# Zeroing and filling in a fused decoder layer: which engine writes the zeros, and in which step

## The chip, the cores and the metric

The kernel runs on one core of one Trainium2 chip. The metric is the device time of one execution in microseconds, lower is better. The kernel before took 576.67 us (median of 3 runs, 576.56 to 577.96). The profile shown here is of one further execution, which took 577.62 us.

## The reference

One decoder layer over x of shape (16, 64, 256), all in float32, in three parts, each with a residual and a layer norm behind it:

```
qkv = silu(x @ w_qkv)                      # 16 batches of 64 rows, 16 heads of 128
o   = lightning_attention(q, k, v, slope)  # (q k^T * decay) v, causal, in each batch; a decay for each head
o   = sigmoid(x @ w_gate) * rmsnorm(o)
x   = layernorm(x + o @ w_out)
x   = layernorm(x + cross_attention(x, ctx, ctx) @ Wc.T + bc)   # 16 heads of 16, 4 key/value groups of ctx
x   = layernorm(x + experts(x))            # router picks 2 of 8 experts for each row,
                                           # expert: (silu(x @ w1.T) * (x @ w3.T)) @ w2.T, 256 -> 704 -> 256
```

The 1024 rows are held as 8 tiles of 128, two batches in each.

## The kernel before

**The attention loop.** 16 heads in 8 pairs, two halves of 512 rows, makes 32 steps, n = 0 to 31. A pair is four steps, s = 0 to 3. In each step TensorE (PE) projects q, k and the gate for one head and one half (three groups of matmuls on split operands), makes the scores of the step before and applies them to v. In s = 0 and s = 1 it also makes v, and the output product of the pair before (`ps_y`, L1275). So steps with s = 0 or 1 are long and steps with s = 2 or 3 short.

**The experts' weights** are split into a high and a low part beside this loop, in 30 chunks of 128 x 1162. Chunk c goes through four places: SyncE (SP) loads it to `wf_raw` (L346); ScalarE (ACT) makes the high part `wf_h` at the end of its step c + 2 (L538); VectorE (DVE) makes the low part `wf_l` in step c + 3 (L913); SP stores both to HBM (`wf_hi` L351, `wf_lo` L357). There are two buffers, so chunk c + 2 may be loaded only when `wf_l` of chunk c is made. ACT runs its instructions in order: while `wf_h` waits for its chunk, the next step's `qT`, `kT` and `v` wait behind it, and PE needs their banks.

**SP's queue** is one list of DMAs, in the order of the code. In step n (`step_loads`) it issues the attention weights of later pairs, the low part of chunk n - 3 (it waits for DVE's `wf_l` of this step), the load of chunk n - 1, then what `cross_loads` and the fills add, then the high part of chunk n - 2. What is added in a step therefore stands behind that step's chunk load and ahead of the next one's.

**The tables and fills that the change touches:**
- `acc` (1 MB, sums of the output products): filled with zeros by a DMA from the tile `zero` before the loop (L443); DVE adds every product to it (`add_out`, L883).
- `k_all` (2 MB) and `v_all` (1.06 MB), the keys and values of the cross attention with zeros around them: zeroed by two DMAs in step 6 (L374, L377).
- keys: 16 loads of 64 KB from `ctxT` (L390), two in each of the steps 8 to 15. Context rows: two loads in step 7 (L382).
- `x_sorted` (8 MB in HBM, rows sorted by expert): eight fills of 1 MB (`fill_x`, L363), in the even steps 16 to 30. The routing scatters rows into it after the loop.
- `y_sorted` (3 MB, the experts' results): three fills (`fill_y`, L368) in steps 19, 23 and 27. ACT waits for them before it loads the first tile.
- `x_rows` is loaded in step 16, the weights `wc`, `wg` and `bc` of the cross part in step 17.

GpSimd (POOL) adds the squares of the attention's output in each step (`add_squares`, L705, as a loop over pairs) and has no other work there.

**After the loop** come the cross attention with the routing, the loads of the first three experts on SP's queue (L453), the experts' tiles, and the gathering of their results.

Of the kernel before, what the change touches and what calls it, by code (L numbers as in the profile page):

```python
# [19 lines left out]
P = 128  # L20
# [33 lines left out]
def decoder_layer(nc, d):  # L54
    with ExitStack() as ctx:
# [6 lines left out]
        def sem(name):  # L62
            return ctx.enter_context(nc.semaphore(name))
# [165 lines left out]
        s_decay = sem("decay_made")  # L229
        s_zero = sem("sums_zeroed")  # L230
        s_hi = sem("hi_made")
# [102 lines left out]
        def _(sp):  # L334
# [36 lines left out]
            def cross_loads(n):  # L371

                if n == 6:
                    sp.dma_start(k_all[:, :, :, :].rearrange("p b f n -> p b (f n)"),  # L374
                                 zero[:, None, :].to_broadcast([P, BATCHES, 2 * P])).then_inc(s_kz, 16)
                    v_flat = v_all[:, :, :, :].rearrange("p b g n -> p (b g n)")
                    sp.dma_start(v_flat.rearrange("p (c n) -> p c n", n=P),  # L377
                                 zero[:, None, 0:P].to_broadcast([P, BATCHES * GROUPS * VW // P, P])
                                 ).then_inc(s_vz, 16)
                if n == 7:  # L380
                    for hh in range(2):
                        sp.dma_start(ctx_rows[hh * SEQ:(hh + 1) * SEQ, :, :],  # L382
                                     d["ctx"].rearrange("(b t) d -> t b d", t=SEQ)).then_inc(s_cl, 16)
                if 8 <= n < 16:
                    r, hh = (n - 8) // 2, n % 2
                    if n == 8:
                        sp.wait_ge(s_kz, 16)
                    for f in range(2):
                        p0, g = r * ROWS + hh * HD, 2 * f + r // 2
                        sp.dma_start(k_all[p0:p0 + HD, :, f, hh * SEQ:(hh + 1) * SEQ],  # L390
                                     d["ctxT"][g * HD:(g + 1) * HD, :].rearrange("d (b t) -> d b t", t=SEQ)
                                     ).then_inc(s_kl, 16)
                if n == 16:
                    sp.dma_start(x_rows[:, :, :], d["x"].rearrange("(t p) n -> p t n", p=P)).then_inc(s_xr, 16)
                if n == 17:
                    sp.dma_start(wc[:, :, :], d["wcT"].rearrange("(k p) n -> p k n", p=P)).then_inc(s_wl, 16)
                    sp.dma_start(wg[:, :, :], d["wgT"].rearrange("(k p) n -> p k n", p=P)).then_inc(s_wl, 16)
                    sp.dma_start(bc[:, :], d["bc"].to_broadcast([P, HID])).then_inc(s_wl, 16)

            def step_loads(n):  # L400
# [19 lines left out]
                cross_loads(n)  # L420
                if n >= 16 and n % 2 == 0:
                    fill_x((n - 16) // 2)
                if n in (19, 23, 27):
                    t0 = 2 * (n - 19)
                    fill_y(t0, t0 + 8)
                if c >= 0:
# [13 lines left out]
            load_wa(1, 0)  # L440
            load_chunk(0)
            sp.wait_ge(s_zt, 1)
            sp.dma_start(acc[:, :, :], zero[:, None, :].to_broadcast([P, TT, HID])).then_inc(s_zero, 16)  # L443
            load_chunk(1)
            for n in range(STEPS):
# [19 lines left out]
            for e in range(SLOTS):  # L465
                load_expert(e)
            sp.wait_ge(s_tab, 1)
            for e in range(SLOTS, E):
# [13 lines left out]
        def _(act):  # L482
# [67 lines left out]

            act.wait_ge(s_vz, 18)
            act.wait_ge(s_cl, 32)
# [58 lines left out]

            act.wait_ge(s_yz, 48)
            act.wait_ge(s_row, 1)
# [15 lines left out]
            def expert_stage(i, par, h, t, y):  # L629
# [21 lines left out]
                if y:  # L651
                    act.wait_ge(s_yr, i)
                    act.dma_start(y_sorted[bass.ds((i - 1) * P, P), :], y_rows[nxt][:, :]).then_inc(s_yst[nxt], 16)
                if h:
# [12 lines left out]
        def _(pool):  # L667
# [38 lines left out]

            for s in range(4):
                add_squares(s, s)
            with pool.Fori(1, PAIRS) as it:
                for s in range(4):  # L710
                    add_squares(4 * it + s, s)
            pool.wait_ge(s_vz, 16)
            for hh in range(2):
                nc.gpsimd.memset(v_all[hh * SEQ:(hh + 1) * SEQ, :, :, 2 * HD + hh:2 * HD + hh + 1], 1.0
                                 ).then_inc(s_vz, 1)
                pool.wait_ge(s_vz, 17 + hh)

# [83 lines left out]
        def _(dve):  # L801
# [76 lines left out]
            def add_out(i, c):  # L878

                for b in range(2):  # L880
                    dve.wait_ge(s_y[b], 2 * i + c + 1)
                    part = acc[:, TH * c + 2 * b:TH * c + 2 * b + 2, :].rearrange("p t n -> p (t n)")
                    nc.vector.tensor_tensor(part, part, ps_y[b][:, :], ALU.add).then_inc(s_ya[b], 1)  # L883

            def step(it, s, first):
# [14 lines left out]
                if s < 2 and not first:  # L900
                    if isinstance(it, int) and it == 1 and s == 0:
                        dve.wait_ge(s_zero, 16)
                    add_out(it - 1, s)
# [647 lines left out]
```

## Time and profile before

| | |
|---|---|
| median of 3 runs | 576.67 us |
| profiled execution: time / span | 577.62 us / 575.9 us |
| PE busy | 517.7 us (90% of the span) |
| DVE, ACT, POOL busy | 316.6, 224.9, 111.0 us |
| DMA on the queue of SP | 120.62 MB, 60.4% of 16 engines' span |
| chain that ended last | PE 63%, DMA 12%, DVE 10%, issue 6%, SPq 3%, ACT 3% |

The page gives busy times, the span in 40 slices, the DMA queues, the chain of waits that ended last and the costliest groups of instructions. In the chain each piece stands with the time at which it started and how long it was; a DMA counts from its issue to its landing. In a timeline the brackets say how long the engine was idle before an instruction and what ended that. "SPq" is SP issuing a DMA; an issue that takes much longer than the usual 0.4 us is one that could not be handed on at once.

### The profile page before, as it was taken

To read this page: it belongs to the slowest core of one execution; us is meant where nothing else is said; L and a number is where in the kernel's file an instruction comes from. 1 tells how busy PE (TensorE), PEld (TensorE's weight loads), DVE (VectorE), ACT (ScalarE), POOL (GpSimd) and SP (SyncE) were. 2 spreads that over 40 slices of the span, in tenths; PEclk is the share of its full clock that TensorE was granted. 3 is DMA by queue.
4 is the path that set the end of the run, shared out by engine and by line. 5 is a ranking of instruction groups with operands and counts; after the bars stand their busy time and mean duration, and the time that the engine had idled before them with its cause. 6 is when DMAs were issued, how large, how long until landed. Compare 5 with 4: busy or idle time off the path is not lost.

```text
span 575.9 us, 11647 instructions
## 1 busy us (share of the span) xinstructions
PE 517.7 (90%) x4024; PEld 461.5 (80%) x4025; DVE 316.6 (55%) x622; ACT 224.9 (39%) x405; POOL 111.0 (19%) x159
## 2 busy tenths in 40 slices
PE   7999997999899999999979798987899999999920
PEld 7889886888798887988868577775899999999920
DVE  5374671774937648467464687646243333333346
ACT  4454543453544545455442564511222222222200
POOL 2010210110202102021022445661000000000164
PEclk9999997999999999999988999997899999999985
DMA  6437599787979989979791888111019585981133
GB/s 217 178 110 223 201 321 335 230 282 210 302 228 370 372 299 295 375 269 369 246 361 49 311 307 328 41 62 55 10 38 347 180 327 222 346 336 47 42 104 123
DMA packets 61052, 130.57 MB, mean 227 GB/s; under 512 B 11488, under 2 KB 35680, under 8 KB 61024
## 3 DMA queue, kind: packets, MB, share of 16 engines
q1 hardware_dynamic: 53440, 120.62, 60.4%
q10 hardware_dynamic: 6048, 5.38, 2.8%
q0 software_dynamic: 1536, 4.20, 2.3%
q8 instruction: 17, 0.28, 0.2%
q14 instruction: 11, 0.09, 0.0%
HBM read 72.92 MB, written 53.00 MB: 219 GB/s over the span
## 4 chain that ended last, share of the span: by engine, by line
PE 63%; DMA 12%; DVE 10%; issue 6%; SPq 3%; ACT 3%; POOL 1%; DVEq 0%; POOLq 0%; ACTq 0%
PE ps_qkgv L1223 16%; PE ps_qkgv L1472 10%; PE ps_y L1275 8%; PE ps_qkgv L1235 7%; PE ps_y L1491 5%; DMA wf_raw<-in_wf 4%; DMA w_l<-wf_lo 4%; PE ps_o L1260 4%; DVE wf_l L913 2%; DMA w_h<-wf_hi 2%; PE ps_s L1249 2%; SPq L453 2%; PE ps_y L1360 2%; PE ps_y L1207 1%; PE ps_y L1392 1%
## 5 line engine op out<-in xcount | busy, mean ns | idle before, releaser
L705 POOL TENSOR_TENSOR sq_acc<-sq_acc,o_sq 128x512 f32<-128x512 f32 x30 | 44.8, 1492 | 229.9 <-ACT o_sq L525 219.8
L1223 PE MATMUL ps_qkgv<-xh,w_l 128*128 128x512 f32 x192 | 66.3, 426 | 0.0
L1223 PE MATMUL ps_qkgv<-xh,w_h 128*128 128x512 f32 x192 | 59.6, 392 | 1.3 <-ACT w_h L487 1.3
L1223 PE MATMUL ps_qkgv<-xl,w_h 128*128 128x512 f32 x192 | 60.2, 395 | 0.0
L913 DVE TENSOR_TENSOR wf_l<-wf_raw,wf_h 128x1162 fp32r<-128x1162 f32 x30 | 55.1, 1837 | 0.0
L866 DVE SCALAR_TENSOR_TENSOR go<-tg,ps_o 128x512 f32<-128x512 f32 x32 | 22.0, 688 | 56.4 <-issue 32.5
L538 ACT ACTIVATE wf_h<-wf_raw 128x1162 fp32r<-128x1162 f32 x30 | 35.3, 1176 | 33.0 <-DMA wf_raw<-in_wf 32.8
L1158 DVE TENSOR_TENSOR hid<-act_h,ps_qkgv 128x352 f32<-128x352 f32 x40 | 20.9, 521 | 47.5 <-ACT act_h L643 47.5
L1472 PE MATMUL ps_qkgv<-w_l,xt_h 128*128 x160 | 41.5, 341 | 5.7 <-DVE xt_l L1162 2.2
L883 DVE TENSOR_TENSOR acc<-acc,ps_y 128x512 f32<-128x512 f32 x32 | 21.9, 688 | 44.1 <-PE ps_y L1275 44.1
L1223 PEld LDWEIGHTS ps_qkgv<-xh,w_h 128*128 128x128 f32 x192 | 36.1, 188 | 9.7 <-ACT w_h L487 1.5
L1223 PEld LDWEIGHTS ps_qkgv<-xl,w_h 128*128 128x128 f32 x192 | 36.4, 189 | 8.3
L1472 PE MATMUL ps_qkgv<-w_h,xt_l 128*128 x160 | 39.5, 329 | 0.0
L643 ACT ACTIVATE act_h<-ps_qkgv 128x352 f32<-128x352 f32 x40 | 18.6, 465 | 53.2 <-PE ps_qkgv L1472 53.2
L1472 PE MATMUL ps_qkgv<-w_h,xt_h 128*128 x160 | 39.3, 327 | 0.0
L1260 PEld LDWEIGHTS ps_o<-pT,v 128*128 128x128 f32 x256 | 32.8, 196 | 5.5 <-DVE pT L859 4.6
L1260 PE MATMUL ps_o<-pT,v 128*128 128x128 f32 x256 | 35.2, 282 | 2.0 <-DVE pT L859 2.0
L1472 PEld LDWEIGHTS ps_qkgv<-w_l,xt_h 128*128 128x128 f32 x160 | 28.1, 193 | 9.7 <-issue 9.6
L1223 PEld LDWEIGHTS ps_qkgv<-xh,w_l 128*128 128x128 f32 x192 | 30.6, 191 | 3.6 <-DVE w_l L836 0.2
L859 DVE TENSOR_TENSOR pT<-ps_s,decay 128x512 f32<-128x512 f32 x32 | 21.9, 686 | 20.3 <-PE ps_s L1249 20.0
L658 ACT ACTIVATE hidT_h<-ps_s 128x512 fp32r<-128x512 f32 x20 | 12.0, 598 | 53.2 <-PE ps_o L1503 53.2
L525 ACT ACTIVATE o_sq<-ps_o 128x512 f32<-128x512 f32 x31 | 18.6, 599 | 34.2 <-DVE go L866 34.2
(221 smaller groups left out, 1123.8 us busy)
## 6 DMA issues: line engine op xcount, KB each, us to landing
wf_raw<-in_wf SPq DMA_DIRECT2D x30, 581.0 KB, 6.0
wf_hi<-wf_h SPq DMA_DIRECT2D x30, 581.0 KB, 7.4
wf_lo<-wf_l SPq DMA_DIRECT2D x30, 581.0 KB, 3.5
w_h<-wf_hi SPq DMA_DIRECT2D x32, 544.0 KB, 5.7
w_l<-wf_lo SPq DMA_DIRECT2D x32, 544.0 KB, 9.1
x_sorted<-zero SPq DMA_DIRECT2D x8, 1024.0 KB, 8.0
w_raw<-in_wa SPq DMA_DIRECT2D x16, 384.0 KB, 6.7
y_sorted<-zero SPq DMA_DIRECT2D x3, 1024.0 KB, 9.0
```

The costliest lines, as they stand in the source:

```text
L538: nc.scalar.activation(wf_h[par][:, :], wf_raw[par][:, :], ACT.Copy).then_inc(s_wfh, 1)
L705: nc.gpsimd.tensor_tensor(half, half, o_sq[s % 2][:, :], ALU.add).then_inc(s_sqa, 1)
L859: nc.vector.tensor_tensor(pT[s % 2][:, :].rearrange("p (j i) -> p j i", j=TH), ps_s[:, :].rearrange("p (j i) -> p j i", j=TH), head.to_bro ...
L866: nc.vector.scalar_tensor_tensor(out=go[s % 2][:, :], in0=tg[s % 2][:, :], scalar=1.0, in1=ps_o[:, :], op0=ALU.add, op1=ALU.mult).then_inc ...
L883: nc.vector.tensor_tensor(part, part, ps_y[b][:, :], ALU.add).then_inc(s_ya[b], 1)
L913: nc.vector.tensor_tensor(wf_l[par][:, :], wf_raw[par][:, :], wf_h[par][:, :], ALU.subtract).then_inc(s_wfl, 1)
L1223: ins = mm(bank[:, :], w[:, k, which, :], x[:, k, toks], start=(i == 0), stop=(i == len(passes) - 1))
L1235: ins = mm(ps_v[:, 2 * j * D:2 * (j + 1) * D], x[:, k, t0:t0 + P], w[:, k, :], start=(i == 0), stop=(i == len(passes) - 1))
L1260: ins = mm(ps_o[:, t], v_sb[c][:, j, a, :], pT[s % 2][:, t], start=True, stop=True)
L1275: ins = mm(ps_y[b][:, t * HID:(t + 1) * HID], g[:, t0:t0 + P], w[:, a, :], start=(n == 0), stop=(n == len(passes) - 1))
L1472: ins = mm(sc_all[:, 2 * c + g, 0:HB], x[par][:, k, :], w[:, bass.ds(at, 1), col:col + HB].rearrange("p a n -> p (a n)"), start=(n == 0), ...
L1491: ins = mm(ps_x[:, 0:HID], x[nxt][:, k, :], w[:, bass.ds(at1, 1), col:col + HID].rearrange("p a n -> p (a n)"), start=(n == 0), stop=(n == ...
```

## The change

The zeros of `acc` are no longer needed: the first output product of each bank is copied, not added. `k_all` is zeroed by POOL in eight pieces of 128 x 512, one behind `add_squares` of steps 0 to 7; `v_all` in four pieces of 128 x 544 in steps 8 to 11; the POOL loop is written out. The fills of `x_sorted` stand in steps 1, 2, 3, 4, 5, 7, 11 and 15; the fills of `y_sorted` behind the loads of the first three experts, and ACT waits for them before its first store of results. The context rows are loaded in step 8, the keys one in each of the steps 10 to 25, `x_rows` in step 26 and the cross part's weights in step 27.

```diff
--- before.py
+++ after.py
@@ -227,7 +227,6 @@
         s_arg = sem("decay_arg")
         s_exp = sem("decay_exp")
         s_decay = sem("decay_made")
-        s_zero = sem("sums_zeroed")
         s_hi = sem("hi_made")
         s_wasp = [sem(f"w{a}_split") for a in range(2)]
         s_wvsp = sem("wv_split")
@@ -370,32 +369,26 @@
             def cross_loads(n):
-                if n == 6:
-                    sp.dma_start(k_all[:, :, :, :].rearrange("p b f n -> p b (f n)"),
-                                 zero[:, None, :].to_broadcast([P, BATCHES, 2 * P])).then_inc(s_kz, 16)
-                    v_flat = v_all[:, :, :, :].rearrange("p b g n -> p (b g n)")
-                    sp.dma_start(v_flat.rearrange("p (c n) -> p c n", n=P),
-                                 zero[:, None, 0:P].to_broadcast([P, BATCHES * GROUPS * VW // P, P])
-                                 ).then_inc(s_vz, 16)
-                if n == 7:
+                if n == 8:
                     for hh in range(2):
                         sp.dma_start(ctx_rows[hh * SEQ:(hh + 1) * SEQ, :, :],
                                      d["ctx"].rearrange("(b t) d -> t b d", t=SEQ)).then_inc(s_cl, 16)
-                if 8 <= n < 16:
-                    r, hh = (n - 8) // 2, n % 2
-                    if n == 8:
-                        sp.wait_ge(s_kz, 16)
-                    for f in range(2):
-                        p0, g = r * ROWS + hh * HD, 2 * f + r // 2
-                        sp.dma_start(k_all[p0:p0 + HD, :, f, hh * SEQ:(hh + 1) * SEQ],
-                                     d["ctxT"][g * HD:(g + 1) * HD, :].rearrange("d (b t) -> d b t", t=SEQ)
-                                     ).then_inc(s_kl, 16)
-                if n == 16:
+                if 10 <= n < 26:
+                    r, hh, f = (n - 10) // 4, (n - 10) // 2 % 2, n % 2
+                    if n == 10:
+                        sp.wait_ge(s_kz, 8)
+                    p0, g = r * ROWS + hh * HD, 2 * f + r // 2
+                    sp.dma_start(k_all[p0:p0 + HD, :, f, hh * SEQ:(hh + 1) * SEQ],
+                                 d["ctxT"][g * HD:(g + 1) * HD, :].rearrange("d (b t) -> d b t", t=SEQ)
+                                 ).then_inc(s_kl, 16)
+                if n == 26:
                     sp.dma_start(x_rows[:, :, :], d["x"].rearrange("(t p) n -> p t n", p=P)).then_inc(s_xr, 16)
-                if n == 17:
+                if n == 27:
                     sp.dma_start(wc[:, :, :], d["wcT"].rearrange("(k p) n -> p k n", p=P)).then_inc(s_wl, 16)
                     sp.dma_start(wg[:, :, :], d["wgT"].rearrange("(k p) n -> p k n", p=P)).then_inc(s_wl, 16)
                     sp.dma_start(bc[:, :], d["bc"].to_broadcast([P, HID])).then_inc(s_wl, 16)
+
+            FILL_STEPS = (1, 2, 3, 4, 5, 7, 11, 15)
             def step_loads(n):
@@ -418,11 +411,8 @@
                     if c + 1 < CHUNKS:
                         load_chunk(c + 1)
                 cross_loads(n)
-                if n >= 16 and n % 2 == 0:
-                    fill_x((n - 16) // 2)
-                if n in (19, 23, 27):
-                    t0 = 2 * (n - 19)
-                    fill_y(t0, t0 + 8)
+                if n in FILL_STEPS:
+                    fill_x(FILL_STEPS.index(n))
                 if c >= 0:
                     store_high(c)
@@ -439,9 +429,8 @@
             sp.wait_ge(s_wasp[0], 1)
             load_wa(1, 0)
             load_chunk(0)
+            load_chunk(1)
             sp.wait_ge(s_zt, 1)
-            sp.dma_start(acc[:, :, :], zero[:, None, :].to_broadcast([P, TT, HID])).then_inc(s_zero, 16)
-            load_chunk(1)
             for n in range(STEPS):
                 step_loads(n)
             store_low(CHUNKS - 1)
@@ -464,6 +453,8 @@
                 sp.wait_ge(s_y[b], 2 * PAIRS)
             for e in range(SLOTS):
                 load_expert(e)
+            for t0 in range(0, MAX_TILES + 1, 8):
+                fill_y(t0, t0 + 8)
             sp.wait_ge(s_tab, 1)
             for e in range(SLOTS, E):
@@ -548,7 +539,7 @@
             nc.scalar.activation(o_sq[(STEPS - 1) % 2][:, :], ps_o[:, :], ACT.Square).then_inc(s_sq, 1)
             high(3)
-            act.wait_ge(s_vz, 18)
+            act.wait_ge(s_vz, 6)
             act.wait_ge(s_cl, 32)
             for hh in range(2):
                 rows = slice(hh * SEQ, (hh + 1) * SEQ)
@@ -609,7 +600,6 @@
                     nc.scalar.activation(x2T[:, :, :].rearrange("p k t -> p (k t)"),
                                          ps_s[:, 0:HID], ACT.Copy).then_inc(s_x2T, 1)
-            act.wait_ge(s_yz, 48)
             act.wait_ge(s_row, 1)
             def load_tile(r, par):
@@ -650,6 +640,8 @@
                                          ).then_inc(s_tH, 1)
                 if y:
                     act.wait_ge(s_yr, i)
+                    if isinstance(i, int) and i == 1:
+                        act.wait_ge(s_yz, 48)
                     act.dma_start(y_sorted[bass.ds((i - 1) * P, P), :], y_rows[nxt][:, :]).then_inc(s_yst[nxt], 16)
                 if h:
                     act.wait_ge(s_ht, i + 1)
@@ -704,16 +696,19 @@
                 pool.wait_ge(s_sqa, n - 1)
                 nc.gpsimd.tensor_tensor(half, half, o_sq[s % 2][:, :], ALU.add).then_inc(s_sqa, 1)
-            for s in range(4):
-                add_squares(s, s)
-            with pool.Fori(1, PAIRS) as it:
-                for s in range(4):
-                    add_squares(4 * it + s, s)
-            pool.wait_ge(s_vz, 16)
+            v_flat = v_all[:, :, :, :].rearrange("p b g n -> p (b g n)")
+            VQ = BATCHES * GROUPS * VW // 4
+            for n in range(STEPS):
+                add_squares(n, n % 4)
+                if n < 8:
+                    nc.gpsimd.memset(k_all[:, 2 * n:2 * n + 2, :, :], 0.0).then_inc(s_kz, 1)
+                elif n < 12:
+                    nc.gpsimd.memset(v_flat[:, (n - 8) * VQ:(n - 7) * VQ], 0.0).then_inc(s_vz, 1)
+            pool.wait_ge(s_vz, 4)
             for hh in range(2):
                 nc.gpsimd.memset(v_all[hh * SEQ:(hh + 1) * SEQ, :, :, 2 * HD + hh:2 * HD + hh + 1], 1.0
                                  ).then_inc(s_vz, 1)
-                pool.wait_ge(s_vz, 17 + hh)
+                pool.wait_ge(s_vz, 5 + hh)
             def inv_root(out, var, eps_ready, done, count, eps):
@@ -880,7 +875,10 @@
                 for b in range(2):
                     dve.wait_ge(s_y[b], 2 * i + c + 1)
                     part = acc[:, TH * c + 2 * b:TH * c + 2 * b + 2, :].rearrange("p t n -> p (t n)")
-                    nc.vector.tensor_tensor(part, part, ps_y[b][:, :], ALU.add).then_inc(s_ya[b], 1)
+                    if isinstance(i, int) and i == 0:
+                        nc.vector.tensor_copy(part, ps_y[b][:, :]).then_inc(s_ya[b], 1)
+                    else:
+                        nc.vector.tensor_tensor(part, part, ps_y[b][:, :], ALU.add).then_inc(s_ya[b], 1)
             def step(it, s, first):
                 n = 4 * it + s
@@ -898,8 +896,6 @@
                         dve.wait_ge(s_y[1], 2 * it - 1 + s - 1)
                     gate(n - 1, (s - 1) % 4)
                 if s < 2 and not first:
-                    if isinstance(it, int) and it == 1 and s == 0:
-                        dve.wait_ge(s_zero, 16)
                     add_out(it - 1, s)
             def chunk_low(it, s):
```

On SP's queue before, steps 5 to 7 of the attention loop. A step is its low part (`wf_lo`), its chunk load (`wf_raw`), what is added, and its high part (`wf_hi`); `k_all` and `v_all` are the tables of the cross attention:

```order
L357 DMA wf_lo<-wf_l 128x1162
L346 DMA wf_raw<-in_wf 128x1162
L351 DMA wf_hi<-wf_h 128x1162
L357 DMA wf_lo<-wf_l 128x1162
L346 DMA wf_raw<-in_wf 128x1162
L374 DMA k_all<-zero 128x16x256
L377 DMA v_all<-zero 128x17x128
L351 DMA wf_hi<-wf_h 128x1162
L336 DMA w_raw<-in_wa 128x768
L357 DMA wf_lo<-wf_l 128x1162
L346 DMA wf_raw<-in_wf 128x1162
L382 DMA ctx_rows<-in_ctx 64x16x64 x2
```

The same place on SP's queue now, from step 5 to the fill of step 7:

```order
L356 DMA wf_lo<-wf_l 128x1162
L345 DMA wf_raw<-in_wf 128x1162
L362 DMA x_sorted<-zero 1024x1x256
L350 DMA wf_hi<-wf_h 128x1162
L356 DMA wf_lo<-wf_l 128x1162
L345 DMA wf_raw<-in_wf 128x1162
L350 DMA wf_hi<-wf_h 128x1162
L335 DMA w_raw<-in_wa 128x768
L356 DMA wf_lo<-wf_l 128x1162
L345 DMA wf_raw<-in_wf 128x1162
L362 DMA x_sorted<-zero 1024x1x256
L350 DMA wf_hi<-wf_h 128x1162
```

Step 6 has lost its two table DMAs; steps 5 and 7 have got a fill of 1 MB each, and the context rows have gone on to step 8.

On POOL, `add_squares` of steps 7 to 9 now, with the pieces of the tables behind each (before, the additions follow each other with nothing between them):

```order
L697 TENSOR_TENSOR sq_acc<-sq_acc,o_sq 128x512
L704 MEMSET k_all 128x512
L697 TENSOR_TENSOR sq_acc<-sq_acc,o_sq 128x512
L706 MEMSET v_all 128x544
L697 TENSOR_TENSOR sq_acc<-sq_acc,o_sq 128x512
L706 MEMSET v_all 128x544
```

Each memset stands behind an addition and ahead of the next step's.

## Rows read from the trace of the kernel before

**Rows 1.** First line of the page: the profiled execution.

```profile
span 575.9 us, 11647 instructions
```

**Rows 2.** Chain of waits, attention loop: start us, length us, what it is.

```profile
58.27 2.88 PE ps_y L1275 x24
...
70.64 5.36 DMA wf_raw<-in_wf
...
77.21 5.49 SPq L351
...
84.51 6.72 DMA wf_raw<-in_wf
...
100.25 2.87 PE ps_y L1275 x24
...
135.88 2.88 PE ps_y L1275 x24
...
172.78 2.88 PE ps_y L1275 x24
...
209.28 2.88 PE ps_y L1275 x24
...
244.91 2.88 PE ps_y L1275 x24
...
280.39 2.88 PE ps_y L1275 x24
```

**Rows 3.** Timeline of ACT: start, length, instruction, idle before and its releaser.

```profile
76.02 1.18 ACT L538 ACTIVATE wf_h<-wf_raw 128x1162 fp32r<-128x1162 f32 x1 [1.60 <-DMA wf_raw<-in_wf]
...
91.41 1.17 ACT L538 ACTIVATE wf_h<-wf_raw 128x1162 fp32r<-128x1162 f32 x1 [8.15 <-DMA wf_raw<-in_wf]
...
155.03 1.18 ACT L538 ACTIVATE wf_h<-wf_raw 128x1162 fp32r<-128x1162 f32 x1 [3.01 <-DMA wf_raw<-in_wf]
...
191.52 1.18 ACT L538 ACTIVATE wf_h<-wf_raw 128x1162 fp32r<-128x1162 f32 x1 [2.60 <-DMA wf_raw<-in_wf]
...
262.58 1.17 ACT L538 ACTIVATE wf_h<-wf_raw 128x1162 fp32r<-128x1162 f32 x1 [1.53 <-DMA wf_raw<-in_wf]
...
395.67 0.87 ACTq L616 DMA_DIRECT2D z<-x_sorted  x2
```

**Rows 4.** Timeline of SP's queue, steps 5 and 6.

```profile
63.18 0.33 SPq L357 DMA_DIRECT2D wf_lo<-wf_l  x1
...
70.27 0.33 SPq L357 DMA_DIRECT2D wf_lo<-wf_l  x1
...
72.07 4.15 SPq L377 DMA_DIRECT2D v_all<-zero  x1
```

**Rows 5.** Stretches: busy time of five engines, PE clock, DMA share, GB/s.

```profile
20.00:32.00 12.00, 12.00 (x86) 10.39 (x85) 3.83 (x6) 5.05 (x9) 0.61 (x1) 1.00 0.12 44
...
92.00:104.00 12.00, 10.39 (x55) 9.80 (x56) 2.22 (x4) 5.42 (x9) 1.29 (x1) 0.72 0.96 301
...
188.00:200.00 12.00, 11.24 (x87) 9.94 (x86) 8.05 (x12) 6.10 (x11) 2.81 (x2) 1.00 1.02 381
...
356.00:368.00 12.00, 11.70 (x187) 10.07 (x188) 8.49 (x28) 5.72 (x13) 8.13 (x17) 1.00 0.22 79
```

**Rows 6.** Timelines of POOL and DVE, and one line of POOL: busy, mean ns.

```profile
67.79 2.45 DVE L913 TENSOR_TENSOR wf_l<-wf_raw,wf_h 128x1162 fp32r<-128x1162 f32 x1
...
306.86 1.27 POOL L705 TENSOR_TENSOR sq_acc<-sq_acc,o_sq 128x512 f32<-128x512 f32 x1 [10.16 <-ACT o_sq L548]
...
308.06 0.50 POOL L714 MEMSET v_all<- 64x64 f32 x2
...
307.33 1.34 DVE L875 TENSOR_TENSOR go_l<-go,go_h 128x512 fp32r<-128x512 f32 x1 [1.18 <-ACT go_h L506]
...
308.60 1.36 DVE L913 TENSOR_TENSOR wf_l<-wf_raw,wf_h 128x1162 fp32r<-128x1162 f32 x1
...
L680 POOL MEMSET zero<- 128x256 f32 x1 | 0.3, 316 | 0.0
```

## The prediction

> **What bounds the kernel now.** I read the chain of waits first, then the timelines of the engines that it names, then stretches for the DMA rate and the clock. The profiled execution took 577.62 us, 1.7 us more than its span [rows 1], and lies 0.95 us above the median of the runs shown, 576.67 us. In the attention loop the chain runs through PE, and it gives a ruler: the output product of every second step of a pair (24 matmuls at L1275) starts at 58.27, 100.25, 135.88, 172.78, 209.28, 244.91 and 280.39 us [rows 2]. The differences are six pairs' worth of loop: A 41.98, B 35.63, C 36.90, D 36.50, E 35.63, F 35.48 us, 222.1 in all. The work is the same in each, so what a pair takes over 35.48 is loss: 6.50, 0.15, 1.42, 1.02, 0.15, 0, together 9.24 us. That is what a change of transfers in this loop can win back there. A holds steps 6 to 9, B 10 to 13, C 14 to 17, D 18 to 21, E 22 to 25, F 26 to 29.
>
> The loss in A has a visible cause. Inside it the chain leaves PE and becomes a chunk load from 70.64, SP stuck from 77.21 for 5.49 us in issuing a store, and the next chunk load, 84.51 to 91.23 [rows 2]. SP is stuck because step 6 put 3.1 MB of table zeros on its queue: issuing the zeros of `v_all` took 4.15 us where a store took 0.33 [rows 4]. ACT then waited 8.15 us for the chunk [rows 3], with `qT` and `v` of the next step behind it, and PE ran out of work. PE pays twice: in 92 to 104 us its granted clock is 0.72 on average [rows 5], which is 12 x 0.28 / 0.5 = 6.7 us at the lower of its two levels (1.2 instead of 2.4 GHz), right behind that idle time.
>
> The smaller losses show in ACT as well. In the second short step of a pair its wait for the chunk was 3.01 us in C, 2.60 in D and 1.53 in F [rows 3]; over F's, that is 1.48 and 1.07, against losses of 1.42 and 1.02. So about 1.5 us of this wait is covered, and what it is longer goes to PE one for one. The load that ends this wait is the one that SP issues in the first short step.
>
> **The change part by part.** I take 381 GB/s, the busiest stretch [rows 5], as what the queue moves: a fill of 1.05 MB is 2.75 us of queue.
>
> *The zeros of the tables leave step 6.* The 3.15 MB were 8.3 us of queue; SP no longer sticks. Step 7's chunk load then goes out right behind DVE's `wf_l`, as in pairs B to F, where step 8's wait costs nothing. A goes from 41.98 to 35.5: 6.5 us won, clock included, since PE has no long idle time before it.
>
> *A fill in step 5* is new and is the one that stands badly: SP's steps 5 and 6 begin only 7.1 us apart (63.18 and 70.27) [rows 4]. Low part, chunk, fill and high part are 2.83 MB or 7.4 us, so step 6's load finds up to a little queue still ahead of it, and it is the load whose lateness PE feels. I take 0.5 us; the bounds are 0 and the whole fill, 2.75. So A: 36.0.
>
> *Fills in steps 1 and 2* go out with DMAs nearly idle (44 GB/s in 20 to 32 us) [rows 5]: nothing. *In steps 3, 4, 7, 11 and 15* they stand behind that step's chunk load, with a long step before SP's next one: the next load's ACT wait is in a long step, where PE has the most cover. Nothing. Without that cover it would be 2.75 each, which is a rival below.
>
> *The fills leave steps 16 to 30 and the `y_sorted` fills 19, 23, 27; `x_rows` and the cross weights leave 16 and 17.* E and F have such fills at the same places as D and lose 0.15 and 0, so fills alone were nearly free there; D's 1.02 I lay to the cross weights of step 17 ahead of step 18's load. They now stand in step 27, where the next load is a long step's. D wins up to 1.02.
>
> *The keys* go from two a step in steps 8 to 15 to one a step in 10 to 25. C's loss, 1.42, lies in the steps with two keys; B, also with two, lost 0.15. For one key a step I bound the loss of a pair from 0 to 0.7 (half of C) and take 0.35 in C, D and E, 0.1 in B. So B 35.6, C, D and E 35.85 each, F 35.5.
>
> *Memsets on POOL.* 256 columns took 0.316 us [rows 6], so 512 or 544 take at most 0.67; twelve of them, 8 us on an engine that is busy for a fifth of the span. The question is DVE. `wf_l` takes 1.36 us, but 2.45 when POOL's addition of squares runs at its start [rows 6]: one waits for the other. With a memset it looks otherwise: `go_l` (two operands) started at 307.33 with an addition running until 308.13 and ended at 308.68, 0.55 behind it, while two memsets ran from 308.06 to 308.56 [rows 6]. It waited for the addition and not for the memsets. I take 0; bounds 0 and 0.67 for each of the four in steps 6, 7, 10 and 11. The Trainium skill (SBUF — State Buffer, "Who interferes with whom") says the same: a VectorE instruction with two SBUF inputs contends with a GpSimd instruction that reads SBUF, not with one that only writes it. Its page GPSIMD Engine Reference ("Key points") names contention with two SBUF inputs without that exception; by that sentence the memsets would cost, as in the first rival.
>
> *The zeros of `acc`* left a queue nobody waited on, and four additions become copies of the same tile: 0, at most a few tenths either way in steps 4 and 5, where DVE waits for PE.
>
> *The `y_sorted` fills behind the third expert's loads*: 3.15 MB, 8.3 us, into a stretch with 79 GB/s (356 to 368 us) [rows 5]. They run beside POOL's scatters; ACT's first tile load is issued only at 395.67 [rows 3], and SP's next instruction behind the fills waits for tables of the routing. 0. If the cover went, the tile load would be late by what the fills push the last scatter.
>
> **Sum.** After the change A to F are 36.0 + 35.6 + 3 x 35.85 + 35.5 = 214.65 us, against 222.1: 7.45 won. On the profiled time that is 577.62 - 7.45 = 570.2; on the median, 576.67 - 7.45 = 569.2 us.
>
> **Rivals.**
> 1. *The memsets hold DVE up.* For it: the 2.45 us `wf_l` beside POOL's addition. Against it: the `go_l` row. Four times 0.67 would go to the load that PE waits for: 2.7 us less won, 571.9 us. Chance 0.07.
> 2. *Part of the wait in A remains.* The zeros go, but step 7 now has a fill and step 8 the context rows in small pieces, and a chunk load behind them is late. If half of the 6.5 stays, 572.5 us. Against it: the chunk load of each step stands ahead of what is added, and steps 8 and 9 are long ones. Chance 0.08.
> 3. *The fills take it back: slower.* If the queue doesn't reach 381 GB/s with fills writing to HBM beside loads, each of the fills of steps 3, 4, 5, 7, 11 and 15 pushes the next chunk load by 2.75 us into ACT's wait with no cover left. Then 16.5 us are lost against the 9.2 that could be won: 584 us. The pair of steps 4 to 7 moves 8.45 MB of its own and three fills, 11.6 MB in 35.5 us: it decides if the queue gives less than 327 GB/s. The stretches show 301 and 381 under load. Chance 0.05.
> 4. *No change that shows.* The loop ends earlier, but the results' fills stretch the scatters and the first tile load is late by the same 7 us: about 576. For it: the queue is shared by 16 engines; against it: some 28 us lie between that stretch and the load. Chance 0.05.
>
> **How the numbers follow.** My forecast has 0.75. Its own bounds: with every pair at 35.5, 9.1 us are won (567.6); with 2.75 in A and 0.7 in B to E, 222.1 - (38.25 + 4 x 36.2 + 35.5) = 3.55 (573.1). Some tenths on each side for the clock after the loop give 566.9 to 573.8, which holds rivals 1 and 2 as well. A difference of 0.3% is 1.7 us, about what can be told from none: faster by that means under 574.9. Forecast, rivals 1 and 2 are faster (0.90; I keep 0.02 of it for a middle case), rival 4 is the same, rival 3 slower: 0.88, 0.07, 0.05.
>
> **What would show it.** Right: the ruler's first difference near 36 us; no ACT wait for a chunk over 3 us in steps 6 to 9; no SP issue over 3 us in steps 6 to 8; full clock in 85 to 105 us; `wf_l` still 1.36 and 2.45 us with memsets of about 0.6 us behind the additions; after the loop the same lengths, with the third expert's loads followed by 8 us of fill. Wrong: a wait at step 7 longer than about 2.5 us (the fill of step 5), `wf_l` over 2.6 us (memsets), waits over 2 us in the second short step of C, D or E (keys), or a first tile load that comes later behind the end of the loop than before.

## The result and the profile after

The changed kernel takes 573.70 us (median of 15 runs, 572.74 to 575.68) beside 577.66 for the kernel before in the same comparison (15 runs): ratio 0.9944, 95% interval 0.9923 to 0.9964. It is faster: by 4.0 us between the medians, by 3.2 us by the ratio, where 7.45 were forecast. The profiled execution of the changed kernel took 573.59 us, 4.03 less than the one of before [rows 1]. Its page begins:

```profile
span 571.8 us, 11612 instructions
```

The chain of waits of the changed kernel (start us, length us, what) shows the ruler, the output product of every second step of a pair, now L1271, with the chunk loads between:

```profile
58.20 2.88 PE ps_y L1271 x24
...
70.97 6.59 DMA wf_raw<-in_wf
...
95.34 2.88 PE ps_y L1271 x24
...
107.70 5.84 DMA wf_raw<-in_wf
...
131.31 2.88 PE ps_y L1271 x24
...
143.68 5.72 DMA wf_raw<-in_wf
...
167.18 2.88 PE ps_y L1271 x24
...
179.54 6.09 DMA wf_raw<-in_wf
...
203.43 2.88 PE ps_y L1271 x24
...
215.79 6.18 DMA wf_raw<-in_wf
...
239.74 2.88 PE ps_y L1271 x24
...
275.21 2.88 PE ps_y L1271 x24
```

Two things are to be seen against [rows 2]. SP's stuck store and the 6.72 us load behind it are gone. And every pair from A to E now has its load on the chain, always the one issued in the first short step (6, 10, 14, 18, 22); before, B and E had none. The differences of the ruler:

| pair | A | B | C | D | E | F | loop |
|---|---|---|---|---|---|---|---|
| before | 41.98 | 35.63 | 36.90 | 36.50 | 35.63 | 35.48 | 222.1 |
| forecast | 36.0 | 35.6 | 35.85 | 35.85 | 35.85 | 35.5 | 214.65 |
| after | 37.14 | 35.97 | 35.87 | 36.25 | 36.31 | 35.47 | 217.0 |

The loop gives 5.1 us, and 1.1 is lost behind it: from the last mark to the span's end it is 296.6 us, and was 295.5.

ACT's timeline in the changed kernel (last column: idle before, and what ended it), the split of the chunk in the second short step of A to F; it answers to [rows 3]:

```profile
77.59 1.18 ACT L529 ACTIVATE wf_h<-wf_raw 128x1162 fp32r<-128x1162 f32 x1 [2.83 <-DMA wf_raw<-in_wf]
...
113.56 1.18 ACT L529 ACTIVATE wf_h<-wf_raw 128x1162 fp32r<-128x1162 f32 x1 [2.08 <-DMA wf_raw<-in_wf]
...
149.42 1.18 ACT L529 ACTIVATE wf_h<-wf_raw 128x1162 fp32r<-128x1162 f32 x1 [1.96 <-DMA wf_raw<-in_wf]
...
185.65 1.18 ACT L529 ACTIVATE wf_h<-wf_raw 128x1162 fp32r<-128x1162 f32 x1 [2.33 <-DMA wf_raw<-in_wf]
...
221.99 1.18 ACT L529 ACTIVATE wf_h<-wf_raw 128x1162 fp32r<-128x1162 f32 x1 [2.42 <-DMA wf_raw<-in_wf]
...
257.38 1.18 ACT L529 ACTIVATE wf_h<-wf_raw 128x1162 fp32r<-128x1162 f32 x1 [1.50 <-DMA wf_raw<-in_wf]
```

What B, C, D and E wait beyond F's 1.50 is 0.58, 0.46, 0.83 and 0.92; what they take beyond F's 35.47 is 0.50, 0.40, 0.78 and 0.84. The wait of 8.15 us is gone. Two signs that the forecast itself had named as wrong are there: A's wait of 2.83 is over 2.5 us, and those of D and E, 2.33 and 2.42, are over 2 us.

The stretch behind the old stall (columns as in [rows 5]):

```profile
92.00:104.00 12.00, 12.00 (x90) 10.64 (x90) 5.81 (x9) 5.23 (x9) 1.79 (x2) 1.00 0.87 226
```

PE is busy all through and its granted clock is full, where it was 0.72. POOL and DVE of the changed kernel in step 6, beside [rows 6]:

```profile
67.46 1.89 POOL L697 TENSOR_TENSOR sq_acc<-sq_acc,o_sq 128x512 f32<-128x512 f32 x1 [7.38 <-ACT o_sq L516]
69.29 0.53 POOL L704 MEMSET k_all<- 128x512 f32 x1
...
68.13 2.45 DVE L909 TENSOR_TENSOR wf_l<-wf_raw,wf_h 128x1162 fp32r<-128x1162 f32 x1
```

The memset takes 0.53 us and `wf_l`, which runs through it, the same 2.45 as before it was there. SP's queue in steps 5 and 6, which answers to [rows 4]:

```profile
63.48 0.43 SPq L345 DMA_DIRECT2D wf_raw<-in_wf  x1
63.96 0.91 SPq L362 DMA_DIRECT2D x_sorted<-zero  x1
64.92 0.91 SPq L350 DMA_DIRECT2D wf_hi<-wf_h  x1
70.61 0.33 SPq L356 DMA_DIRECT2D wf_lo<-wf_l  x1
70.97 0.43 SPq L345 DMA_DIRECT2D wf_raw<-in_wf  x1
71.45 0.89 SPq L350 DMA_DIRECT2D wf_hi<-wf_h  x1
```

No issue is stuck, but the load of step 6 (70.97) has step 5's fill and two stores ahead of it and a store at once behind it; it is the 6.59 us row of the chain.

### The profile page after: what moved, and what is told of

Same layout as the page of the kernel before. It is cut to its first block, busy times and chain, and to the rows that moved or that the text cites. A ratio compares the mean times of both kernels' runs of the same rounds, so it can differ in the third digit from the quotient of the medians.

```text
span 571.8 us, 11612 instructions
## 1 busy us (share of the span) xinstructions
PE 516.4 (90%) x4024; PEld 460.2 (80%) x4025; DVE 316.4 (55%) x622; ACT 224.5 (39%) x405; POOL 116.9 (20%) x171
## 4 chain that ended last, share of the span: by engine, by line
PE 62%; DMA 13%; DVE 11%; issue 6%; ACT 3%; SPq 2%; POOL 2%; DVEq 0%; ACTq 0%; POOLq 0%
PE ps_qkgv L1219 15%; PE ps_qkgv L1468 10%; PE ps_y L1271 9%; PE ps_qkgv L1231 7%; PE ps_y L1487 6%; DMA wf_raw<-in_wf 5%; DMA w_l<-wf_lo 4%; PE ps_o L1256 3%; DVE wf_l L909 3%; DMA w_h<-wf_hi 2%; PE ps_s L1245 2%; SPq L442 2%; PE ps_y L1356 2%; PE ps_y L1203 1%; POOL v_all L763 1%
## 5 line engine op out<-in xcount | busy, mean ns | idle before, releaser
L1468 PE MATMUL ps_qkgv<-w_l,xt_h 128*128 x160 | 41.6, 342 | 5.5 <-DVE xt_l L1158 2.2
L881 DVE TENSOR_TENSOR acc<-acc,ps_y 128x512 f32<-128x512 f32 x28 | 19.2, 688 | 37.7 <-PE ps_y L1271 37.7
L1468 PE MATMUL ps_qkgv<-w_h,xt_l 128*128 x160 | 39.5, 329 | 0.0
L1468 PE MATMUL ps_qkgv<-w_h,xt_h 128*128 x160 | 39.5, 329 | 0.0
L1468 PEld LDWEIGHTS ps_qkgv<-w_l,xt_h 128*128 128x128 f32 x160 | 28.1, 194 | 9.6 <-issue 9.5
L516 ACT ACTIVATE o_sq<-ps_o 128x512 f32<-128x512 f32 x31 | 18.6, 599 | 35.5 <-DVE go L861 35.5
```

The costliest lines, as they stand in the source:

```text
L1468: ins = mm(sc_all[:, 2 * c + g, 0:HB], x[par][:, k, :], w[:, bass.ds(at, 1), col:col + HB].rearrange("p a n -> p (a n)"), start=(n == 0), ...
```

## The experiments

The first theory was place: step 5's fill costs A, the rest is the keys behind the loads of steps 10, 14, 18 and 22. Its rival was amount: the queue carries more bytes in these steps, and whatever leaves one step is paid in another. In the table, "wait" is ACT's for the chunk in the second short step of A to E.

| kernel | A | B | C | D | E | loop | wait in A, B, C, D, E | median us (runs), ratio to before |
|---|---|---|---|---|---|---|---|---|
| after | 37.14 | 35.97 | 35.87 | 36.25 | 36.31 | 217.0 | 2.83 2.08 1.96 2.33 2.42 | 573.70 (15), 0.9944 |
| E1 | 36.09 | 36.00 | 35.82 | 35.83 | 36.13 | 215.4 | 1.76 2.08 1.91 1.93 2.23 | 573.07 (6), 0.9915 [0.9882, 0.9949] |
| E2 | 37.04 | 36.02 | 36.19 | 36.17 | 35.93 | 217.1 | 2.71 2.10 2.28 2.26 2.03 | 573.70 (9), 0.9932 [0.9906, 0.9958] |
| E3 | 36.33 | 35.99 | 36.83 | 35.52 | 35.54 | 215.7 | 2.02 2.08 2.92 1.60 1.63 | 571.59 (6), 0.9890 [0.9859, 0.9921] |
| E4 | 36.39 | 35.94 | 35.97 | 36.04 | 36.07 | 215.9 | 2.06 2.04 2.06 2.13 2.16 | 573.98 (8), 0.9905 [0.987, 0.994] |
| E5 | 36.27 | 35.47 | 35.53 | 35.54 | 35.53 | 214.0 | 1.95 1.34 1.62 1.62 1.62 | 569.72 (6), 0.9863 [0.9832, 0.9895] |
| E6 | 36.71 | 35.47 | 35.47 | 35.87 | 35.82 | 215.1 | 2.38 1.49 1.44 1.96 1.92 | 573.17 (1) |
| E7 | 35.88 | 35.47 | 35.47 | 35.47 | 35.47 | 213.2 | 1.10 1.35 1.23 1.30 1.19 | 568.39 (5), 0.9852 [0.9823, 0.9881] |
| E8 | 35.94 | 35.85 | 35.98 | 35.47 | 35.47 | 214.8 | 1.61 1.95 2.07 1.50 1.19 | 572.67 (1) |
| E9 | 36.75 | 35.47 | 35.85 | 35.79 | 35.65 | 215.0 | 2.42 1.48 1.95 1.88 1.75 | 572.20 (4), 0.9895 [0.9847, 0.9943] |
| E10 | 35.87 | 35.51 | 35.53 | 36.59 | 35.63 | 214.6 | 1.24 1.60 1.63 2.68 1.72 | 571.81 (4), 0.9895 [0.986, 0.993] |

The kernel before, measured beside, took 578.49 (E1 to E4), 576.27 (E5 to E8) and 578.75 us (E9, E10), so ratios carry over and microseconds don't.

**E1: step 5's fill goes to step 19.**

```diff
-            FILL_STEPS = (1, 2, 3, 4, 5, 7, 11, 15)
+            FILL_STEPS = (1, 2, 3, 4, 7, 11, 15, 19)
```

> The changed kernel with the fill of step 5 moved to step 19. Theory (place): a fill costs where the next chunk load is the one of a first short step, because PE feels that load's lateness; the fill of step 5 made pair A 37.14 us instead of 35.5. Then A falls to 35.5 to 35.9 us, D (with step 19) stays within 0.2 of 36.25, and the kernel is about 1.4 us faster than the changed one (573.7), 572.3. Rival (amount): what costs is how much the queue moves in the loop; then the same fill costs about the same in D, the sum of the six pairs stays 217.0 within 0.3 and the time 573.7.

A falls by 1.05 us to 36.09, and D, where the fill went, doesn't rise (36.25 to 35.83). So the fill of step 5 costs A something, and it can be had free elsewhere; the rival's payment doesn't come. How much it costs is less sure than one profile says. E4 and E6 below have the same order on SP's queue as E1 up to step 9, and their A is 36.39 and 36.71, with the load of step 6 landing in 5.82 and 6.14 us where it took 5.53 in E1. The profiled executions as wholes, 573.81 us here and 573.59 of the changed kernel, don't show the gain: 1.9 us more lie behind the last mark in E1.

**E2: keys two at a time, none behind the loads of steps 10, 14, 18, 22.**

```diff
-                if 10 <= n < 26:
-                    r, hh, f = (n - 10) // 4, (n - 10) // 2 % 2, n % 2
+                KEY_STEPS = (11, 12, 15, 16, 19, 20, 23, 24)
+                if n in KEY_STEPS:
+                    r, hh = KEY_STEPS.index(n) // 2, KEY_STEPS.index(n) % 2
...
+                    for f in range(2):
```

> The changed kernel with the sixteen key loads in steps whose next chunk load has a long step's cover: two each in steps 11, 12, 15, 16, 19, 20, 23, 24. Theory (place): B to E fall from 35.97, 35.87, 36.25, 36.31 to 35.5 to 35.7 each, 2.0 to 2.4 us in all, about 571.5; the chunk loads issued in steps 10, 14, 18 and 22 land in 5.3 to 5.5 us instead of 5.7 to 6.2. Rival (amount): the same sixteen loads cost the same in sum, B to E stay at 144.4 us within 0.5, time 573.7.

B to E keep 35.9 to 36.2. They were to fall to 35.5 to 35.7. The part of the theory that laid their loss to the keys falls.

**E3: the kernel before with the zeros on GpSimd alone** (and `acc` copied in place of its zeros); fills, keys, `x_rows` and cross weights stay where they were. The edit against the kernel before, shortened:

```diff
-                if n == 6:
-                    sp.dma_start(k_all[...], zero...).then_inc(s_kz, 16)
-                    sp.dma_start(v_flat..., zero...).then_inc(s_vz, 16)
...
+                if n < 8:
+                    nc.gpsimd.memset(k_all[:, 2 * n:2 * n + 2, :, :], 0.0).then_inc(s_kz, 1)
+                elif n < 12:
+                    nc.gpsimd.memset(v_flat[:, (n - 8) * VQ:(n - 7) * VQ], 0.0).then_inc(s_vz, 1)
```

> The kernel before with one part of the change alone: acc, k_all and v_all zeroed as in the changed kernel (GpSimd, first products copied); all fills, keys, context rows and cross weights where they were before. Theory: the whole of A's loss was the zeros of step 6, so A falls from 41.98 to 35.5 to 36.2, and B to F stay at 35.63, 36.90, 36.50, 35.63, 35.48 within 0.15: 6 us won in the loop, more than the 5.1 of the whole change, about 571.7. Rival: a part of A's wait comes from the context rows of step 7 and the keys of step 8, which are still there: A 37.5 to 39, about 574.

The loop comes to 215.7: the zeros alone win 6.4 us there, and the rest of the change gave 1.3 of it back (in time, ratio 0.9890 against 0.9944). D and E, with fills right behind the loads of steps 18 and 22 and the cross weights still in step 17, are at 35.5; C, with two keys behind step 14's load, is at 36.83.

**E4: E1 and E2 together.**

```diff
+                KEY_STEPS = (11, 12, 15, 16, 19, 20, 23, 24)
...
+            FILL_STEPS = (1, 2, 3, 4, 7, 11, 15, 19)
```

> The changed kernel with both moves: the fill of step 5 in step 19, the keys two each in steps 11, 12, 15, 16, 19, 20, 23, 24. Theory (place): all six pairs at 35.5 to 35.8, sum 213.0 to 214.0 instead of 217.0, about 570 us, faster than both kernels. Rival (amount): 217 and 573.7, the same bytes on the same queue.

With no fill in step 5 and no key behind the loads, every pair from B to E takes 36.0 and every load 5.8 to 5.9 us. Those of C and D, from the chain of waits of E4:

```profile
142.86 5.81 DMA wf_raw<-in_wf
...
178.82 5.89 DMA wf_raw<-in_wf
```

SP's queue around the first of them:

```profile
142.86 0.42 SPq L345 DMA_DIRECT2D wf_raw<-in_wf  x1
143.33 0.90 SPq L350 DMA_DIRECT2D wf_hi<-wf_h  x1
144.27 0.49 SPq L335 DMA_DIRECT2D w_raw<-in_wa  x1
```

Only F, with `x_rows` behind its load in step 26, has 35.46 (35.74 in E2, with the same order). A new theory: what counts is what SP issues right behind the load. The store of the chunk's high part there makes it late; a fill or a large load between keeps the store off.

**E5: E4 with the fills behind the loads of steps 6, 10, 14, 18 and 22**, where the first theory would have them worst.

```diff
-            FILL_STEPS = (1, 2, 3, 4, 7, 11, 15, 19)
+            FILL_STEPS = (1, 2, 6, 10, 14, 18, 22, 30)
```

> The kernel of e4_both with six of the eight fills put directly behind the chunk load of the first short steps: fills in steps 1, 2, 6, 10, 14, 18, 22 and 30. New theory (what follows the load): a chunk load of a first short step lands in 5.3 us when a large DMA stands between it and the step's store of the high part, and in 5.7 to 5.9 when that store follows at once, and PE feels the difference; that is why e4_both's pairs A to E stayed at 35.9 to 36.4 without keys. Then the loads of steps 6, 10, 14, 18, 22 land in 5.2 to 5.5 us, B to F are 35.4 to 35.6, A 35.7 to 36.0, sum 213.0 to 213.8. Rival (bytes on the queue): a fill of 1 MB in a step that is short on DMA time makes the next loads late; B to E at 36.0 or more, sum 216 to 218.

B to E go to 35.5: 1 MB more on the queue right behind the load, and the load lands sooner. ACT's timeline of E5, the waits of B and C, and SP's queue ahead of the second:

```profile
112.13 1.18 ACT L531 ACTIVATE wf_h<-wf_raw 128x1162 fp32r<-128x1162 f32 x1 [1.34 <-DMA wf_raw<-in_wf]
...
147.89 1.17 ACT L531 ACTIVATE wf_h<-wf_raw 128x1162 fp32r<-128x1162 f32 x1 [1.62 <-DMA wf_raw<-in_wf]
```

```profile
142.49 0.43 SPq L345 DMA_DIRECT2D wf_raw<-in_wf  x1
142.96 0.91 SPq L362 DMA_DIRECT2D x_sorted<-zero  x1
143.93 0.92 SPq L350 DMA_DIRECT2D wf_hi<-wf_h  x1
```

**E6 and E8: a different follower in each pair**, on E4, one run each, `x_rows` in step 24, the keys spread to fit. E6: A store, B fill, C store moved away, D one key, E two keys, F store. E8: A fill, B two keys, C store, D fill, E store moved away, F one key. The edit of E6, shortened; E8 has `LATER = (22,)` and fills in steps 1, 2, 3, 4, 6, 11, 15 and 18:

```diff
-            FILL_STEPS = (1, 2, 3, 4, 7, 11, 15, 19)
+            LATER = (14,)
+            FILL_STEPS = (1, 2, 3, 4, 7, 10, 11, 15)
...
+                if n - 1 in LATER:
+                    store_high(c - 1)
...
-                if c >= 0:
+                if c >= 0 and n not in LATER:
```

> The kernel of e4_both with another follower of the chunk load in each first short step: A (step 6) the store as it is; B (10) a fill of 1 MB; C (14) the store of the high part moved behind the next step's chunk load, so that the next load of attention weights follows; D (18) one key; E (22) two keys; F (26) the store alone, since x_rows is loaded in step 24. Theory (what follows the load): landing 5.2 to 5.5 us and 35.5 in B; 5.7 to 6.0 and 35.9 to 36.1 in F, which had 35.46 with x_rows behind the load; D 5.9 to 6.3 and 36.1 to 36.4; E 6.3 to 6.8 and 36.5 to 37.0; C 5.2 to 5.5 if it is the store that competes with the load, 5.7 or more if only a fill helps. Rival: the pair's place in the loop sets it, whatever follows; then B to E 36.0 and F 35.5.

> As e6_mixed_a with the followers permuted: A (step 6) a fill; B (10) two keys; C (14) the store as it is; D (18) a fill; E (22) the store later; F (26) one key. Theory (what follows the load): D 35.5, A 35.7 to 36.0, C 35.9 to 36.1, B 36.3 to 37, F 36.1 to 36.4, E as C of e6_mixed_a. Rival (place in the loop): A 36.4, B to E 36.0, F 35.5.

By follower, in B to F of both: fill 5.25 and 5.26 us from issue to landing, store moved away 5.19 and 4.95, store alone 5.63 and 5.83, one key and store 5.72 and 5.94, two keys and store 5.68 and 5.71. A pair takes 35.47 with the first two and 35.8 to 36.1 with the others, in whatever pair it stands. One or two keys ahead of the store don't shield the load as a fill does. Nor do they cost more here than the store alone, though 36.1 to 36.4 was expected for one and 36.3 to 37.0 for two.

**E7: E4 with the store of the high part of steps 6, 10, ... 26 issued a step later**, behind the next chunk load.

```diff
+            LATER = (6, 10, 14, 18, 22, 26)
...
+                if n - 1 in LATER:
+                    store_high(c - 1)
                 cross_loads(n)
...
-                if c >= 0:
+                if c >= 0 and n not in LATER:
```

> The kernel of e4_both with the store of the high part of every first short step (6, 10, 14, 18, 22, 26) issued behind the chunk load of the next step. If the store that follows competes with the load: loads land in 5.2 to 5.5 us, pairs 35.4 to 35.6, sum 213 to 214, about 2 us faster than e4_both. If only a fill behind the load helps: pairs as in e4_both, 36.0, or later, since the second short step's load then has that store behind it.

All pairs but A are at the floor, 35.47. SP's queue and ACT's wait in C of E7, beside those of E4 and E5:

```profile
141.94 0.42 SPq L345 DMA_DIRECT2D wf_raw<-in_wf  x1
142.41 0.89 SPq L335 DMA_DIRECT2D w_raw<-in_wa  x1
```

```profile
146.94 1.18 ACT L534 ACTIVATE wf_h<-wf_raw 128x1162 fp32r<-128x1162 f32 x1 [1.23 <-DMA wf_raw<-in_wf]
```

568.39 us, ratio 0.9852 against 0.9944: it beats both kernels. From E5, 0.9863, its time can't be told apart.

**E9: the changed kernel with E7's edit alone; E10: E3 with it.** The diff is E7's, on other ground:

```diff
+            LATER = (6, 10, 14, 18, 22, 26)
```

> The changed kernel with one edit: the store of the high part of steps 6, 10, 14, 18, 22 and 26 is issued one step later, behind the next step's chunk load. Fills and keys stay where the change put them (a key still stands right behind the loads of steps 10, 14, 18, 22). Theory that the store which follows the load makes it late: all six loads land in 5.0 to 5.3 us (5.7 to 6.2 before in steps 10 to 22), pairs B to E take 35.5 each and the loop 214.2 (A 36.7, since step 5's fill stays), 2.8 us less than the changed kernel. Rival, that the keys behind the loads do it: the loads of steps 10 to 22 stay at 5.7 to 6.2 us, B to E at 35.9 to 36.3, and the loop at 217.0.

> The kernel before with the zeros on GpSimd and the copies in place of acc's zeros, and with the store of the high part of steps 6, 10, 14, 18, 22 and 26 issued one step later; fills and keys stay as in the kernel before (two keys right behind the loads of steps 10 and 14). Theory that the store makes the load late: A falls from 36.3 to 35.9, B from 36.0 to 35.5, C from 36.8 to 35.5, the loop from 215.7 to 213.4. Rival, that the two keys of steps 10 and 14 do it by themselves: B and C stay at 36.0 and 36.8, and the loop ends at 215.3.

Neither falls out clean. In E9 B is free (35.47), but C, D and E keep 0.38, 0.32 and 0.18 with one key behind their loads. Over B to E the loss against 35.47 is, on average, 0.63 with keys and store (after), 0.54 with the store alone (E4), 0.22 with keys alone (E9) and 0 with neither (E7). E1 and E2 turn the first two round, 0.48 with keys and store and 0.61 with the store alone, so beside the store one key makes no difference that these runs can tell. Two keys a step in step after step did in C, with the store: 36.90 in the kernel before, 36.83 in E3; why not in B as well (35.63 and 35.99) isn't settled. That the keys are what E9 keeps isn't shown: B of E9 has a key behind its load as well, and loses nothing. In E10 the same two keys that stood in C of E3 remain, and C falls from 36.83 to 35.53; without the store they cost nothing there. But D rises to 36.59, though its load is followed by a fill. The chain of E10 names that load:

```profile
177.39 6.44 DMA wf_raw<-in_wf
```

Its predecessors are the cross weights of step 17, as in the kernel before (6.36); in E3, with the same order ahead of it, it landed in 5.36. Weights that are still under way don't decide it: in E10 the last of them had landed (177.31) before the load was issued, in E3 it landed at 180.06, after the load's issue at 179.79. What does isn't settled.

## Why the forecast was right in direction and too large

*The zeros leave step 6: right, but A does not reach 35.5.* The 8.15 us wait, the stuck issue and the half clock went together. E3 does this alone and has A at 36.33, 5.65 less. What is missing to 6.5 is the store behind step 6's load (E3's wait of 2.02 us is 0.5 over F's) and 0.4 that A keeps in every version (35.87 to 35.94 at best). This 0.4 stands ahead of DVE's `go` of step 6, as idle time that the trace calls issue (it waited for nothing that shows). The changed kernel and then the kernel before:

```profile
66.06 0.69 DVE L861 SCALAR_TENSOR_TENSOR go<-tg,ps_o 128x512 f32<-128x512 f32 x1 [1.65 <-issue]
```

```profile
65.72 0.69 DVE L866 SCALAR_TENSOR_TENSOR go<-tg,ps_o 128x512 f32<-128x512 f32 x1 [1.24 <-issue]
```

It is 1.65 in all ten runs too, and 1.23 or 1.24 in step 10 of every kernel. E3 and E10 have the zeros' part alone, so it comes with that part; which of its pieces brings it stays open.

*A fill in step 5: the size was wrong.* 0.5 us was taken, with bounds of 0 and 2.75. Without it A is 36.09, 36.39 and 36.71 (E1, E4, E6: the same order), with it 37.14 and 37.04 (the changed kernel, E2): 0.7 between the means; E7 and E9 differ by 0.87. So the fill costs more than was taken for it and stays well inside the bounds, but a single profile doesn't give it to better than some 0.3 us.

*Fills, `x_rows` and cross weights leave steps 16 to 30: the step that failed.* The forecast read from E and F of the kernel before that a fill at that place is "nearly free" and gave its leaving nothing but a gain in D. What the rows showed was not a harmless fill but a pair at its floor *because* a fill stood between the load and the store. SP's queue right behind the load of step 22, in E, before and then after:

```profile
222.12 0.90 SPq L363 DMA_DIRECT2D x_sorted<-zero  x1
223.06 0.88 SPq L351 DMA_DIRECT2D wf_hi<-wf_h  x1
```

```profile
216.26 0.90 SPq L381 DMA_DIRECT2D k_all<-in_ctxT  x1
217.20 0.66 SPq L350 DMA_DIRECT2D wf_hi<-wf_h  x1
```

This load took 5.47 us before and 6.18 after. With the shield gone D and E take 36.25 and 36.31; E5 puts it back and brings the 36.04 and 36.07 of E4 to 35.54 and 35.53. The forecast had no price for the store in any pair: it allowed 1.15 us in B to E, as the keys', and 2.5 were lost there; with the store and no key behind the loads E2 and E4 lost 2.4 and 2.1. The rows of before did not tell the two apart: C, with two keys and the store, waited 3.01 us, but B, with the same, only 1.71, and E, with a fill, 1.72. D's gain of 1.02 was there to be had (35.52 in E3), but the change took it back. That the cross weights were D's loss is neither shown nor excluded (E3 against E10).

*Keys one a step: the amount fits in C, the reason doesn't.* C came out at 35.87, as forecast. But E2 and E4, with no key behind the loads, keep 36.0: without the keys the store does it. B, set at 0.1, lost 0.5.

*The wait in the second short step goes to PE one for one: right*, and the most useful reading of the profile: from B to F, wait beyond 1.5 us and loss agree within 0.1 us in the changed kernel and in E7, E8 and E9, and E5's pairs of 1.34 and 1.62 are at 35.47 and 35.5.

*Memsets, copies and fills of results: right.* `wf_l` stayed at 1.36 and 2.45 us, a memset took 0.52 to 0.56 us (0.67 was the bound). The copy of the changed kernel, on DVE's timeline, takes the 0.69 us that the addition took:

```profile
59.68 0.69 DVE L879 COPY acc<-ps_y 128x512 f32<-128x512 f32 x1 [2.07 <-PE ps_y L1271]
```

The `y_sorted` fills, on SP's queue, and ACT's first tile load behind them in the changed kernel:

```profile
353.97 2.48 SPq L367 DMA_DIRECT2D y_sorted<-zero  x3
```

```profile
390.62 0.87 ACTq L606 DMA_DIRECT2D z<-x_sorted  x2
```

The load comes 115.4 us behind the last mark, and came 115.3 behind it before [rows 2, 3]: the fills cost nothing there. With `wf_l` unchanged rival 1 falls, with the tile load on time rival 4; rival 2 has no wait for the chunk left in step 8, and rival 3 would have a longer loop.

*Nothing was set for what lies behind the loop: 1.1 us lost.* The largest piece, 0.8, is the tail, from the end of the last matmul of L1468 on, and it goes with the clock. Here is the last result product, on PE's timeline of the changed kernel and of the kernel before:

```profile
545.71 1.64 PE L1487 MATMUL ps_y<-w_l,hidT_h 128*128 x6 [2.40 <-DVE hidT_l L1169]
547.15 1.48 PE L1487 MATMUL ps_y<-w_h,hidT_l 128*128 x6
```

```profile
550.51 1.08 PE L1491 MATMUL ps_y<-w_l,hidT_h 128*128 x6 [2.40 <-DVE hidT_l L1173]
551.42 0.88 PE L1491 MATMUL ps_y<-w_h,hidT_l 128*128 x6
```

And its stretch in the one and in the other (PE first, granted clock third from the right):

```profile
545.70:549.50 3.80, 3.77 (x18) 3.56 (x18) 0.00 (x0) 0.00 (x0) 2.63 (x3) 0.59 0.38 107
```

```profile
550.50:553.10 2.60, 2.51 (x18) 2.30 (x18) 0.04 (x1) 0.00 (x0) 1.99 (x3) 1.00 0.37 107
```

The same idle time of 2.40 us stands ahead of both. In the changed kernel the granted clock is 0.59 and the product takes 3.77 us of PE in place of 2.51; 0.5 of that comes back behind it (22.35 us from its end to the span's, and 22.83 before). That the change itself brings the 1.1 isn't shown. Behind the last mark the runs took from 294.3 us (E7) to 298.6 (E1), and 295.5 in E2, which differs from the changed kernel in the keys of the loop alone.

**The account.** Against the forecast the loop lacks 1.14 in A, 0.37 in B, 0.40 in D and 0.46 in E, together 2.4 us; 1.1 us more were lost behind it. That is the distance from 7.45 to the 4.0 of the profiled executions. A is the largest part: 35.47, 0.4 ahead of `go`, 0.5 for the store (E4 against E7) and 0.7 for the fill make 37.1, of which the forecast had 35.5 and 0.5. The stall in A and the direction came from reading the rows; that C came out to within 0.02 us was luck, since E2 and E4 lose as much in C without the keys.

## What to carry to other kernels

A place at which a transfer costs nothing may be one at which it helps: before moving it away, look at what will then stand next to the critical load, on both sides of it. Here the store that followed the load with a deadline was best held back: moving it one step later won 2.6 us in the loop over E4, and putting fills between, E5, won 1.9. Undo a change of many parts one by one: one part of this one, alone, gave more in the loop than the whole.

## What the runs showed of the hardware

*A 581 KB load lands sooner or later by what follows it on its queue.* In B to F, followed at once by a 581 KB store it took 5.6 to 6.0 us (E2, E4, E6, E8), by a 1 MB fill 5.1 to 5.4 (E3, E5, E6, E8), by a 384 KB load with the store moved away 4.95 to 5.2 (E6, E7, E8). Why a fill, which also writes to HBM, disturbs less than a store isn't shown. Some loads don't fit: with `x_rows`, a 1 MB load, behind it F's took 5.26 in E4 and 5.60 in E2; with two keys and the store behind, C's took 6.77 in the kernel before and 6.67 in E3, B's 5.47 and 5.84, those of E6 and E8 5.7; D's took 6.4 in the kernel before and in E10, with a fill behind it. The same order gave 5.53, 5.82 and 6.14 in A (E1, E4, E6), so one load says little; the pairs taken together separate.

*Where the clock falls behind the loop moves the time by as much as most edits in it.* Ahead of the routing PE's granted clock is below full in both kernels shown here, but not equally, 0.80 and 0.93. Stretches of 25 us from some 10 us behind the last mark on, of the changed kernel and then of E7:

```profile
285.00:310.00 25.00, 20.67 (x137) 18.74 (x136) 12.05 (x17) 8.17 (x11) 6.14 (x7) 0.80 0.44 174
```

```profile
281.00:306.00 25.00, 20.67 (x150) 18.35 (x149) 13.65 (x20) 8.40 (x12) 6.39 (x7) 0.93 0.49 185
```

PE is busy for 20.67 us of both and does 137 matmuls in the one, 150 in the other. From the loop's end to the experts' first matmul E7 takes 116.0 us and the changed kernel 118.6, though E7's edits lie ahead of it; E2 takes 117.6, E5 and E10 118.7, and E1, E3, E4, E6, E8 and E9 take 120. So of the 6.1 us between the profiled runs of E7 (567.51) and of the changed kernel, 3.8 are the loop's and 2.6 this stretch's, which isn't shown to be the edit's doing; the rest gives 0.3 back. E4 won 1.1 us in the loop and gave 1.7 back behind it, ahead of the experts' first matmul: its granted clock is 0.91 in 334 to 374 us, where the changed kernel has 1.00 in 335 to 375.
